# Two-layer cross-attention on one core: scratch layouts with contiguous heads, a divided output projection, and a reordered VectorE queue

## What was changed

Three groups of edits. First, the stacks: scratch for queries and keys goes from [group][row][high/low] to [row][high/low][group], so that the three groups of a row lie next to each other; one store of q instead of two, and loads of the stacks in pieces of three heads (3 x 256 and 3 x 73 elements) instead of one. The stacks and the row of maxima get nine places instead of eight. Second, the layer-1 output projection becomes two jobs in two places of a slot (`OUT` 1 behind the channel scores `CS`, `OUT` 0 where both were); in the last two slots it stands around `M1`, and there the channel product `S2` goes ahead of the layer-1 values. Third, orders: VectorE does the additions of x1 ahead of the reciprocal of the layer-1 denominators, SyncE loads `xkeys` behind the layer-1 gathers and stores the output behind the next batch's loads, and in slots 0 and 1 the setup products `V0`, `CA` and `V1`, the first channel gather and VectorE's `layer0_rows` move.

```diff
         if i == 0:
             jobs(0, "K0", *range(6))
         if s4 and not s1:
-            jobs(e, "OUT", 0, 1)
+            jobs(e, "OUT", 0)
         if s1:
             jobs(b, "Q", 0)
         if s3:
             jobs(d, "M1")
+        if s4 and not s1:
+            jobs(e, "OUT", 1)
         if s1:
             jobs(b, "Q", 1)
         if i == 0:
             jobs(0, "V0", 0, 1, 2)
+        if i == 1:
+            jobs(0, "V1", 0, 1, 2, 3)
         if s3:
             jobs(d, "SC1", *range(8))
         if d == LAST:
@@ -63,6 +68,8 @@
             jobs(d, "PVD", 0)
         if s1:
             jobs(b, "CS", *range(6))
+        if s4 and s1:
+            jobs(e, "OUT", 1)
         if s3:
             jobs(d, "SC1", 8, 9, 10, 11)
         if d == LAST:
@@ -72,22 +79,25 @@
         if s1:
             jobs(b, "SM", 0, 1, 2)
         if i == 0:
-            jobs(0, "V0", *range(3, B))
+            jobs(0, "V0", 3)
             jobs(0, "CA", 0, 1)
+            jobs(0, "V0", *range(4, B))
...
         if i == 1:
-            jobs(0, "V1", *range(B))
+            jobs(0, "V1", 4, 5, 6, 7)
+        if s2 and not s1:
+            jobs(c, "S2")
         if s3 and d < LAST:
-            jobs(d, "PV1", *(range(3) if s4 and s1 else range(1)))
+            jobs(d, "PV1", *(range(3) if s4 else range(1)))
         if s1:
             jobs(b, "M0")
         if i == 0:
             jobs(0, "WK2", 0, 1)
             jobs(0, "V2W", 0, 1)
-        if s2:
+        if s2 and s1:
             jobs(c, "S2")
         if s4 and s1:
-            jobs(e, "OUT", 0, 1)
-        elif s3 and d < LAST:
+            jobs(e, "OUT", 0)
+        elif s3 and not s4:
             jobs(d, "PV1", 1, 2)
         if i == 1:
...
-        k_d, q_d = dram("k0_scratch", (3, 120, 2, B, KEYS0)), dram("q0_scratch", (3, 120, 2, SQ))
-        klo_d = dram("k0lo_scratch", (3, 120, B, KEYS0))
+        k_d, q_d = dram("k0_scratch", (120, 2, B, 3 * KEYS0)), dram("q0_scratch", (120, 2, 3 * SQ))
+        klo_d = dram("k0lo_scratch", (120, B, 3 * KEYS0))
...
             def load_k0s(b):
-                sp.dma_start(k0s[b % 2][0:2 * D0, :, :].bitcast(f32),
-                             k_d.rearrange("g r v b k -> (g r) v b k")[0:H, :, b, :].rearrange("(h d) v k -> (d v) h k", d=D0)).then_inc(k0s_in[b % 2], 16)
-                sp.dma_start(k0s[b % 2][2 * D0:3 * D0, :, :].bitcast(f32),
-                             klo_d.rearrange("g r b k -> (g r) b k")[0:H, b, :].rearrange("(h d) k -> d h k", d=D0)).then_inc(k0s_in[b % 2], 16)
+                sp.dma_start(k0s[b % 2][0:2 * D0, :, :].bitcast(f32).rearrange("p (h g) k -> p h (g k)", g=3),
+                             k_d.rearrange("(h d) v b n -> (d v) b h n", d=D0)[:, b]).then_inc(k0s_in[b % 2], 16)
+                sp.dma_start(k0s[b % 2][2 * D0:3 * D0, :, :].bitcast(f32).rearrange("p (h g) k -> p h (g k)", g=3),
+                             klo_d.rearrange("(h d) b n -> d b h n", d=D0)[:, b]).then_inc(k0s_in[b % 2], 16)
 
...
+                def load_rows1():
+                    sp.wait_ge(u1_st, 64 * (d + 1))
+                    if d:
+                        sp.wait_ge(at1lo_ready, d)
+                    rows = u1_d.rearrange("s j d q -> (s j d) q")
+                    sp.dma_start(atu1[:, 0:2, :], rows[0:256].rearrange("(a p) q -> p a q", p=128)).then_inc(at1u_in, 16)
+                    for odd in range(2):
+                        sp.dma_start(atu1[64 * odd:64 * odd + 64, 2, :], rows[256:320]).then_inc(at1u_in, 16)
+
+                def spread_reciprocals1():
+                    sp.wait_ge(rec1_st, 16 * (d + 1))
+                    if d:
+                        sp.wait_ge(at1hi_ready, d)
+                    heads = r1_d.rearrange("s (j q) -> (s j) q", q=SQ)
+                    for k in range(2):
+                        sp.dma_start(rb1[:, k, :], heads[8 * k:8 * k + 8].unsqueeze(1).to_broadcast([8, D1, SQ])).then_inc(rb1_in, 16)
+                    for odd in range(2):
+                        sp.dma_start(rb1[64 * odd:64 * odd + 64, 2, :], heads[16:20].unsqueeze(1).to_broadcast([4, D1, SQ])).then_inc(rb1_in, 16)
+
+                def gather_channel(n):
+                    drained(sp, "CU", n, 0, 1)
+                    sp.dma_start(denc[:, :], uc[D0:128:64, :, :]).then_inc(denc_in, 16)
+
...
-                    for v, part in enumerate((q0hi, q0lo)):
-                        sp.dma_start(q_d[:, :, v].rearrange("g r q -> r g q"), part.bitcast(f32)).then_inc(q_st, 16)
+                    sp.dma_start(q_d.rearrange("r v n -> r (v n)"), q0[:, :, :, :].bitcast(f32).rearrange("p v g q -> p (v g q)")).then_inc(q_st, 16)
...
-                    sp.wait_ge(q_st, 32 * (b + 1))
-                    rows = q_d.rearrange("g r v q -> (g r) v q")[0:H]
-                    sp.dma_start(q0s[0:2 * D0, :, :].bitcast(f32), rows.rearrange("(h d) v q -> (d v) h q", d=D0)).then_inc(q0s_in, 16)
-                    sp.dma_start(q0s[2 * D0:3 * D0, :, :].bitcast(f32), rows[:, 0].rearrange("(h d) q -> d h q", d=D0)).then_inc(q0s_in, 16)
-                    if b:
-                        load_xkeys(b)
+                    sp.wait_ge(q_st, 16 * (b + 1))
+                    rows = q_d.rearrange("(h d) v n -> (d v) h n", d=D0)
+                    sp.dma_start(q0s[0:2 * D0, :, :].bitcast(f32).rearrange("p (h g) q -> p h (g q)", g=3), rows).then_inc(q0s_in, 16)
+                    rows = q_d[:, 0].rearrange("(h d) n -> d h n", d=D0)
+                    sp.dma_start(q0s[2 * D0:3 * D0, :, :].bitcast(f32).rearrange("p (h g) q -> p h (g q)", g=3), rows).then_inc(q0s_in, 16)
                 if s1:
...
-                if s4:
-                    store_out(e)
+                if s1 and b:
+                    load_xkeys(b)
                 if s3 and d < LAST:
                     sp.wait_ge(rec1_ready, d + 1)
...
+                    if s1:
+                        load_rows1()
+                        spread_reciprocals1()
+                    else:
+                        spread_reciprocals1()
+                        load_rows1()
                 if b + 1 < B:
                     if s2:
                         drained(sp, "O", c, 0, 1, 2)
                     load_xt(b + 1)
                     load_k0s(b + 1)
+                if s4:
+                    store_out(e)
                 if i == 0:
                     drained(sp, "V2W", 0, 0, 1)
                     for v, src in enumerate((v2whi.bitcast(f32), v2wlo.bitcast(f32))):
...
                     sp.wait_ge(rec0_ready, b + 1)
                     sp.dma_start(r0_d.rearrange("e n -> (e n)").rearrange("(p n) -> p n", p=128), rec0[:, :]).then_inc(rec0_st, 16)
+                    if b == 0:
+                        gather_channel(0)
                     sp.wait_ge(u0_st, 32 * (b + 1))
...
-                    layer1_out(f)
-                if s2:
-                    dve.wait_ge(denc_in, 16 * (c + 1))
-                    nc.vector.reciprocal(recc[:, :], denc[:, :]).then_inc(recc_ready, 1)
-                    dve.wait_ge(at0u_in, 48 * (c + 1))
-                    dve.wait_ge(rb0_in, 48 * (c + 1))
-                    tt(atu0[0:120, 0:2, :], atu0[0:120, 0:2, :], rb0[0:120, 0:2, :], ALU.mult)
-                    tt(atu0[0:80, 2, :], atu0[0:80, 2, :], rb0[0:80, 2, :], ALU.mult).then_inc(at0_ready, 1)
+                    layer1_out(0)
+                if s2:
+                    channel_reciprocals()
+                if s4 and not s1:
+                    layer1_out(1)
+                if i > 1 and s2:
+                    layer0_rows()
                 if s1:
                     ca_maxima(*range(6))
+                if s4 and s1:
+                    layer1_out(1)
...
+                if i == 1:
+                    layer0_rows()
...
-                if s3 and d < LAST:
-                    dve.wait_ge(den1_in, 16 * (d + 1))
-                    nc.vector.reciprocal(rec1[:, :], den1[:, :]).then_inc(rec1_ready, 1)
                 if s2:
                     if c >= 3:
                         dve.wait_ge(out_st, 16 * (c - 2))
@@ -1053,6 +1108,9 @@
                         is_full(dve, "O", m, c)
                         tt(x1[c % 3][:, m, :], ps_of("O", m, c)[:, 0:SQ], xt[c % 2][:, m, :], ALU.add)
                         tt(x1hi[:, m, :], ps_of("O", m, c)[:, 0:SQ], xt[c % 2][:, m, :], ALU.add).then_inc(free_of("O", m, c), 1)
+                if s3 and d < LAST:
+                    dve.wait_ge(den1_in, 16 * (d + 1))
+                    nc.vector.reciprocal(rec1[:, :], den1[:, :]).then_inc(rec1_ready, 1)
```

More of the change, by code:

```diff
@@ L20 @@
 CA_ROW = 96
+STACK = 9
 WQ0C, WOC, WQ1C = H + CA_ROW - G0[2] + HT, 384, 384
@@ L174, in xattn_kernel @@
         wk2 = sb("wk2", [128, PAIRS, B * HT])
-        kt0hi = sb("kt0hi", [120, 3, B, KEYS0], f32r)
+        kt0hi = sb("kt0hi", [120, B, 3, KEYS0], f32r)
         kbd0 = sb("kbd0", [120, 2 * KB + 146], f32r)
-        k0s = [sb(f"k0s{i}", [128, HEADS0, KEYS0], f32r) for i in range(2)]
-        kp1 = sb("kp1", [128, 3, B, 2 * KEYS1])
```

(125 more changed lines are left out.)

4 lines of the change are left out of this document (2 added, 2 removed).

## The program it belongs to

```python
def layer0(x, ctx):                      # 8 heads, x: (8, 256, 320), ctx: (8, 77, 192)
    enc, ca = ctx[:, :73], ctx[:, 73:]
    hs = mha(x @ Wq, enc @ Wk, enc @ Wv)
    ca_q1 = einsum('btc,th->bch', ca, Wq_ca)[:, linspace(0, 191, 256)]
    ca_hs1 = mha(ca_q1, x, x)
    ca_hs2 = mha(ca_hs1 @ Wq, ca @ Wk_ca, ca @ Wv_ca)
    return (hs + ca_hs2) @ Wout + b_out + x

def layer1(x, ctx):                      # 20 heads
    probs = softmax(q @ k.T / 4)
    return (probs @ v) @ Wo + bo + x     # q = x @ Wq, k = ctx @ Wk, v = ctx @ Wv

out = layer1(layer0(x, ctx), ctx)
```

## Where the time went without the edit

| | before |
|---|---|
| median of 2 runs | 379.47 us (376.95 to 382.0) |
| the profiled execution | 379.83 us, its span 378.1 us |
| PE busy | 336.8 us, 89% of the span |
| DVE, ACT, POOL busy | 190.3, 162.6, 120.6 us |
| granted TensorE clock, mean | 0.934 |
| chain that ended last | PE 33%, DMA 27%, SyncE's queue 21%, DVE 7%, ACT 7%, nothing the profile shows 4% |
| DMA packets | 54468, 56.11 MB; 17680 of them under 512 B |

### Profiler output for the unedited kernel

One profiled execution on the slowest core, in us unless ns is written; L12 is line 12 of the kernel. 1 busy time (PEld: TensorE's weight loads), 2 busy tenths in 40 slices (PEclk: granted clock), 3 DMA queues, 4 the chain that ended last, 5 costly groups with the idle time before them and its releaser, 6 DMA issues.

```text
span 378.1 us, 7973 instructions
## 1 busy us (share of the span) xinstructions
PE 336.8 (89%) x3044; PEld 256.8 (68%) x3044; DVE 190.3 (50%) x431; ACT 162.6 (43%) x343; POOL 120.6 (32%) x124
## 2 busy tenths in 40 slices
PE   3998975999989979999999899799998999787885
PEld 2767664578767666888686777676767777556843
DVE  4552106272673267336842785168427853523654
ACT  2542361407462647063817462537174625440150
POOL 4846050035231443154226341433153212122201
PEclk9996999899996997699999999989999999956898
DMA  8998933713338544864496357634964574305011
GB/s 242 257 334 274 214 123 104 173 35 114 98 117 177 155 142 131 177 182 143 117 218 202 97 156 182 176 118 116 218 175 123 157 183 143 92 22 147 19 43 42
DMA packets 54468, 56.11 MB, mean 148 GB/s; under 512 B 17680, under 2 KB 47472, under 8 KB 54432
## 3 DMA queue, kind: packets, MB, share of 16 engines
q1 hardware_dynamic: 54432, 55.61, 54.1%
HBM read 36.12 MB, written 19.10 MB: 146 GB/s over the span
## 4 chain that ended last, share of the span: by engine, by line
PE 33%; DMA 27%; SPq 21%; DVE 7%; ACT 7%; issue 4%; POOL 1%; POOLq 0%; DVEq 0%; ACTq 0%
DMA q_scratch<-q 7%; DMA den<-u 5%; ACT prob L784 4%; PE bank L628 4%; DMA u0b_scratch<-u 3%; PE bank L481 3%; DMA u_scratch<-u 3%; PE bank L748 2%; PE bank L464 2%; DMA denc<-uc 2%; PE bank L451 2%; PE bank L654 2%; DVE negm L909 2%; DMA q0s<-mt 2%; SPq L414 2%
## 5 line engine op out<-in xcount | busy, mean ns | idle before, releaser
L784 ACT ACTIVATE prob<-bank 77x512 f32<-77x512 f32 (+1 forms) x96 | 41.3, 529 | 18.8 <-PE bank L526 18.7
L1166 POOL TENSOR_TENSOR at0lo<-atu,at0hi 120x512 fp32r<-120x512 f32 x8 | 14.9, 1862 | 103.0 <-ACT at0hi L774 103.0
L909 DVE TENSOR_REDUCE negm<-bank 128x5 f32<-128x385 f32 (+2 forms) x88 | 42.2, 548 | 4.1 <-PE bank L764 4.1
L868 ACT ACTIVATE prob<-bank 73x512 f32<-73x512 f32 x32 | 16.4, 592 | 53.8 <-PE bank L712 53.8
L1174 POOL TENSOR_TENSOR xlo<-x,xhi 128x256 fp32r<-128x256 f32 x16 | 11.4, 734 | 69.8 <-DVE xhi L1055 69.8
L909 DVE TENSOR_REDUCE negmc<-bank 128x2 f32<-128x512 f32 x48 | 29.4, 681 | 4.1 <-PE bank L536 4.0
L524 PE MATMUL bank<-q,kp 32*77 32x256 f32 x320 | 24.9, 391 | 6.2 <-ACT prob L784 3.9
L774 ACT ACTIVATE q<-bank 120x512 fp32r<-120x512 f32 (+3 forms) x32 | 15.7, 490 | 34.0 <-PE bank L455 33.8
L1059 DVE TENSOR_TENSOR atu<-atu,rb 128x768 f32<-128x768 f32 x7 | 6.7, 959 | 41.2 <-DMA rb<-rec_scratch 41.2
L1103 POOL TENSOR_TENSOR cast<-ca,small 96x1536 fp32r<-96x1536 f32 x8 | 22.0, 2752 | 12.6 <-PE bank L718 12.4
L748 PE MATMUL bank<-prob,xkeys 128*64 128x192 f32 x256 | 25.3, 341 | 0.6 <-ACT prob L875 0.4
(11 more groups left out here) (174 smaller groups left out, 861.2 us busy)
## 6 DMA issues: line engine op xcount, KB each, us to landing
q_scratch<-q SPq DMA_DIRECT2D x16, 360.0 KB, 4.0
q0s<-q_scratch SPq DMA_DIRECT2D x8, 640.0 KB
xt<-in_xt SPq DMA_DIRECT2D x8, 384.0 KB, 4.9
u_scratch<-u SPq DMA_DIRECT2D x8, 384.0 KB, 3.3
out_t<-x SPq DMA_DIRECT2D x8, 384.0 KB, 4.3
xkeys<-in_xkeys SPq DMA_DIRECT2D x8, 352.0 KB, 8.1
q0s<-q_scratch SPq DMA_DIRECT2D x8, 320.0 KB
rbc<-recc_scratch SPq DMA_DIRECT2D x16, 144.0 KB, 2.7
```

The source lines that it names most:

```text
L784: nc.scalar.activation(p1[:, h:h + n, :].rearrange("p h q -> p (h q)"), ps_of("SC1", j, d)[0:KEYS1, 0:n * SQ], ACT.Exp, scale=SCALE1)\
L868: nc.scalar.activation(p0[:, 2 * j:2 * j + 2, :].rearrange("p h q -> p (h q)"), ps_of("SC0", j, b)[0:KEYS0, :], ACT.Exp, scale=SCALE0)\
L909: return nc.vector.tensor_reduce(out=out, in_=in_, axis=AX, op=ALU.max, negate=True)
```

## Measured

The edit cost 3.5% of the run time.

The changed kernel is slower: 394.47 us median (11 runs) beside 381.99 us (10 runs of the kernel before on the same chips), a ratio of 1.0352 with a 95% interval of 1.029 to 1.0414. Executions of one kernel fall into shorter and longer ones; medians here are over all runs, while each ratio and its interval compare the shorter ones alone. The profiled execution took 393.9 us, with a span of 392.1 us.

The account below looks back on a forecast made before the run. PE was taken as the ceiling, busy 34.4 of 38 us in slot 6. Gains of 5 us (middle), 3 (slot 1), 2 (tail) and 1 (setup) made 379.5 - 11 = 368.5, put at 369.5 us, between 362 and 377.5.

Parts of the forecast that it names:

- the lateness: Middle slots: the reciprocal behind six x1 additions comes 1 to 1.5 us later, and with it the spread and next xt load.
- PE's wait behind the next load: PE's wait for ScalarE's uc copies, behind the split of xt: 5.0 us in four slots, expected to stay.
- bad case: Late reciprocal holds SyncE's queue 1.5 us in six slots, PE's clock falls: 383 us; slower by over 2% given 0.06.
- the divided projection: Tail, 327 to 360 us, PE idle 6.4 us: the split output projection fills the gap around M1, gaining 2 us.
- 4 us up to slot 2: Start of the kernel: 3 us from filling slot 1 and 1 us from setup.
- The V1 products: Slot 1's start, 45 to 62 us, PE idle 4.7 us: four V1 products and the earlier channel gather gain 3 us.
- The earlier setup products: Setup: CA products moved earlier gain 1 us.
- The 5 us forecast for the middle from the stacks: Middle slots: longer pieces and one q store less shorten SyncE's queue, gaining 5 us in all from PE's idle time.
- A hold of the queue: Slot 6: one store holds SyncE's queue 3.05 us; the stack changes should take away most of that.

## Looking back

### Why the prediction was wrong

The forecast was 369.5 us, faster by 2.6%; the kernel became slower, 394.47 us beside 381.99 us in the medians, 3.5% by the ratio.

**The main cause is the layer-1 reciprocal behind the x1 additions.** With that one order undone and everything else of the change kept, the kernel took 378.39 us beside 380.15 us of the kernel before (ratio 0.990, interval 0.981 to 0.9996). With that order alone put into the kernel before, it took 397.12 us in the median, and its shortest run, 388.13 us, was above all 13 runs of the unchanged kernel. So the move makes the loss: alone it costs 2.2% by the profiled executions and 4.5% by the medians, and inside the change about 4.5%, for the rest of the change gives about 1%.

**The step that failed: the lateness was seen, but called nearly free.** The prediction said that the reciprocal would come 1 to 1.5 us later and that PE's wait behind the next load would stay as it was; its bad case ended at 383 us, and it gave 6% to a loss of more than 2%. The lateness was about right: in the slot from 218 to 256 us before, the reciprocal started 1.4 us after PE's first product for x1, and in the same slot of the changed kernel 2.4 us after it. What hangs on it was priced wrong. It is one instruction of 0.4 us, but SyncE's single order of transfers waits for it, and behind it stand the spread, the next xt and keys, and the gather of the layer-0 denominators. ScalarE, which splits the next batch into high and low parts, waited 23.0 us for xt instead of 12.1, PE's wait for ScalarE's copy behind that split went from 5.0 to 15.4 us, and six slots took 232.8 us instead of 223.7. The order also spent a gain of the change: with the reciprocal put back it started 4.4 us after the gather of its denominators was issued in that slot, where it had been 6.5 us before and was 6.6 us in the changed kernel.

**The tail was left out.** The prediction counted "six slots" of lateness and credited the last stretch with a gain of 2 us from the divided projection. In slot 8 the denominators are there early: before, the reciprocal ran 3.7 us ahead of the first x1 addition, because PE was still busy with the products that x1 needs. Moved behind, it started 2.0 us after that addition, at the head of a path (store, spread, multiply, split) that PE waits for with nothing else ahead in its order. PE was idle for 6.3 us, and the output projection came 16.0 us after the first x1 addition instead of 10.4. With this move alone in the kernel before, it came 13.4 us after; the rest lies between the reciprocal and the multiply, 10.1 us instead of 7.5, where the changed kernel loads the rows behind the spread. No run changed that order alone. With the reciprocal put back in slot 8 alone, the projection came after 10.0 us and the tail took 32.6 us, as before the change (32.5); so that order costs nothing there, and the forecast 2 us of the divided projection did not come.

**Part of the tail's loss is not shown to come from the move.** The tail took 42.4 us, 9.9 us more. Of these 5.6 us are the later projection, and 3.4 us a later group of 64 matmuls that ran at the lower clock, in 7.05 us instead of 3.66. With the reciprocal put back in every slot the same group took 7.05 us again and that tail 38.0 us; with the reciprocal late in the kernel before, it took 3.66 us. Why the clock fell there stays open.

**VectorE's queue passes the delay on.** The multiply by the reciprocals waited 9.72 us for its rows in the tail, and eight layer-1 maxima, which do not need it, started only behind it at 363.30 us; the last of PE's products for them had ended at 359.4 us. No wait of PE for these maxima shows in the tail. The Trainium skill says of ScalarE and VectorE that they are strict FIFO ("TensorE: Matmul & The Clock Gate", section "Architectural detail: the array is 16× 32×32, not 1× 128×128"); the trace agrees, with those maxima behind the wait of 9.72 us. A run that issued the next batch's loads ahead of the reciprocal's store showed what it can cost in the middle: PE's wait for the copy was gone, but the multiply came 4.1 us later in the slot read above, PE waited 23.4 us for maxima standing behind it, and the kernel took 400.78 us.

**The gain at the start was about the size forecast, in part by luck.** Forecast: 4 us up to slot 2; in the profile 4.99 us (116.89 instead of 121.88). Three more profiled executions had this same start, and reached slot 2 at 117.4, 119.3 and 121.5 us, so the 5 us are the best of four. The V1 products filled slot 1: PE was busy 15.23 of the 17 us from 45 to 62 us, before 12.31. The earlier setup products show no gain of their own: PE was done with setup at 39.75 us and then waited 4.70 us for the stack of queries, which came only 0.2 us sooner than before (44.41 and 44.64 us).

**The 5 us forecast for the middle from the stacks did not come.** SyncE's hold at one store did fall in the slot read above, from 3.05 to 0.71 us, and packets fell from 54468 to 39244. But with the reciprocal put back, slots 2 to 8 took 224.4 us, where the kernel before took 223.7 (one execution each, the first the longest of eleven runs); the hold in that slot was 2.08 us again. A hold of the queue was taken for a cost of the slot, and pieces three times as long for a shorter transfer; neither was shown by a row.

### What to carry to other kernels

Before an instruction goes behind others in an engine's queue, ask what it starts on other engines, and compare when its own input lands with when theirs does: the short one at the head of a long path goes first, above all where the engine would only have waited. Price such a move slot by slot, and the last slots apart: where no next batch is left to work on, PE has nothing to fill a delay with. Take a hold of a transfer queue for a gain only where the trace shows an engine waiting for what stands behind it.

### What the runs showed of the hardware

Longer pieces did not make the stack of queries land sooner. From the last of its issues to PE's release it took 8.12 us after (36.29 to 44.41 us) and 7.70 us before (36.94 to 44.64 us), with pieces of 3 KB instead of 1 KB, 1080 KB instead of 960 KB, and the queues 0.93 and 0.94 busy up to 45 us. The Trainium skill ("DMA: Bandwidth & Descriptors", section "Why small descriptors are slow (HBM only)") gives a fixed overhead for each packet, which weighs most in small ones; this agrees with a small effect at 1 KB, but no run here separates the size of the pieces from the bytes added by the ninth place.

Behind a gap PE ran slower for a while. In the tail the granted clock read 0.72 over 5.6 us in which PE did nothing, 0.58 over the 4.4 us behind, and 1.00 after that. In the three executions in which PE had waited 3.4 to 6.3 us for `at1hi`, the first matmul of the output projection took 0.55 us and the next like it 0.41; in the three in which it had waited 0.5 us or less, 0.36 and 0.28 or 0.29.

The later fall, to 0.50 from 378 us on, came while PE was busy, and no run ties it to the gap: the 64 matmuls took 7.05 us also in an execution without the gap, and 3.66 us in two with gaps of 3.4 and 4.6 us.
